# The LSTM weights turned and split one routing later in a graph and mixture-of-experts kernel

**Trace summary.** How to read it: one execution, slowest core, us unless ns; L and a number is a source line. 1 busy time by engine, 2 the same in 40 slices (tenths; PEclk the granted TensorE clock), 3 DMA queues, 4 the chain that set the end, 5 groups by cost and what they waited for, 6 DMA issues and landing times.

```text
span 1303.0 us, 25225 instructions
## 1 busy us (share of the span) xinstructions
PE 1056.5 (81%) x7641; PEld 846.3 (65%) x7641; DVE 743.2 (57%) x2127; ACT 704.7 (54%) x1559; POOL 535.4 (41%) x592
## 2 busy tenths in 40 slices
PE   4798447968999898899888488899698899898940
PEld 3473236867878766778765356778566768797930
DVE  6555788656233746566845855766945467622232
ACT  2476446654465656576646456576556566544410
POOL 6000063775770760000056776000076562176546
PEclk9898758989999999999989799999799999999985
DMA  9312226444332421011215333111122333256532
GB/s 273 125 34 87 56 84 174 102 100 112 100 111 58 102 69 33 25 46 39 61 54 152 106 79 78 29 46 41 34 76 68 76 84 83 70 137 142 137 93 77
DMA packets 180120, 112.45 MB, mean 86 GB/s; under 512 B 105898, under 2 KB 162432, under 8 KB 180000
## 3 DMA queue, kind: packets, MB, share of 16 engines
q1 hardware_dynamic: 159488, 65.06, 19.9%
q0 software_dynamic: 20512, 45.84, 12.3%
HBM read 33.11 MB, written 55.44 MB: 68 GB/s over the span
## 4 chain that ended last, share of the span: by engine, by line
PE 54%; DVE 24%; ACT 7%; POOL 7%; issue 6%; DMA 2%; DVEq 0%; POOLq 0%; ACTq 0%; SPq 0%
PE ps L869 16%; PE ps L853 4%; PE ps L854 4%; PE ps L855 4%; POOL slots_in L660 3%; PE ps L880 3%; POOL arena L675 3%; ACT hid L1218 3%; PE ps L933 3%; PE ps L765 3%; PE ps L935 2%; PE ps L730 2%; PE ps L934 2%; PE ps L905 2%; PE ps L739 2%
## 5 line engine op out<-in xcount | busy, mean ns | idle before, releaser
L675 POOL DMA_INDIRECT arena<-slots_out,slot x256 | 248.9, 972 | 157.0 <-issue 98.6
L660 POOL DMA_INDIRECT slots_in<-hid,slot x208 | 204.2, 982 | 250.3 <-DVE slot L1600 186.8
L1218 ACT ACTIVATE hid<-ps,bsum 128x256 f32<-128x256 f32 (+2 forms) x312 | 155.8, 566 | 127.8 <-PE ps L945 86.4
L853 PE MATMUL ps<-hid,W1h 128*128 128x256 f16 x680 | 190.3, 280 | 15.5 <-DMA hid<-slots_in 14.1
L855 PE MATMUL ps<-hid,W1l 128*128 128x256 f16 x680 | 190.6, 280 | 0.0
L1171 ACT ACTIVATE hid<-ps,eb 128x256 f32<-128x256 f32 x340 | 136.7, 474 | 99.6 <-PE ps L855 95.6
L854 PE MATMUL ps<-hid,W1h 128*128 128x256 f16 x680 | 190.5, 280 | 0.0
L1171 ACT ACTIVATE arena<-ps,eb 128x256 f32<-128x256 f32 x340 | 137.0, 475 | 97.3 <-PE ps L855 95.1
L660 POOL DMA_INDIRECT slots_in<-arena,slot x48 | 47.0, 980 | 342.8 <-DVE slot L1600 329.1
L869 PE MATMUL ps<-W,arena 128*128 x1360 | 168.4, 277 | 9.3 <-DVE hid L1622 9.3
L1622 DVE TENSOR_TENSOR hid<-ps,eb 128x256 f32<-128x256 f32 x170 | 72.0, 423 | 179.4 <-PE ps L869 165.0
(11 more groups left out here) (247 smaller groups left out, 1866.0 us busy)
## 6 DMA issues: line engine op xcount, KB each, us to landing
slots_out<-hid SPq DMA_DIRECT2D x170, 128.0 KB
slots_in<-zero POOLq DMA_DIRECT2D x45, 256.0 KB, 5.9
arena<-in_L_ffn_W SPq DMA_DIRECT2D x16, 256.0 KB, 2.7
arena<-slots_out,slot POOLq DMA_INDIRECT x256
out<-x_tok SPq DMA_DIRECT2D x16, 256.0 KB
slots_in<-hid,slot POOLq DMA_INDIRECT x208, 2.3
hid<-slots_in SPq DMA_TRANSPOSE x170
eb<-in_L_ffn_b SPq DMA_DIRECT2D x2, 512.0 KB, 12.2
```

Of the source, the lines that this page charges most:

```text
L660: pool.indirect_dma_start(slots_in[b], bass.IndirectOffsetOnAxis(ap=slot[:, l, k, t:t + 1], axis=0), lnh[t // 4][:, t % 4, :], None).then_ ...
L675: pool.indirect_dma_start(ygat[:, t % (4 * RINGC), k, :], None, slots_out[inst], bass.IndirectOffsetOnAxis(ap=slot[:, l, k, t:t + 1], axis ...
L853: mm(o, wh, b[:, 0:BLK], start=True, stop=False)
L1218: act.activation(gate[:, gt, 0:w], ps[:, gt, 0:w], ACT.Tanh, scale=(1.0 if gt == 2 else 0.5) / (SC * HSC), bias=bsum[:, (p - 1) * 4 + gt:( ...
```

**Old kernel.**

- time, median of 3 runs: 1306.34 us (1304.53 to 1308.29)
- profiled execution: 1304.75 us, span 1303.0 us
- TensorE matmul busy: 1056.5 us, 81%
- VectorE busy: 743.2 us, 57%
- ScalarE busy: 704.7 us, 54%
- GpSimd busy: 535.4 us, 41%
- chain that ended last: PE 54%, DVE 24%, ACT 7%, POOL 7%, issue 6%, DMA 2%
- mean granted TensorE clock: 0.92 of full speed

**Task.**

```python
x = x + _L0_gnn_ref(_layernorm(x), adj, ...)   # aggregate, two linear layers, batch norms
x = x + _L0_ffn_ref(_layernorm(x), ...)        # experts 128 -> 512 -> 128, top 2 of 8
x = x + _L1_gnn_ref(_layernorm(x), adj, ...)   # two graph products, then four LSTMs
x = x + _L1_ffn_ref(_layernorm(x), ...)        # experts 128 -> 512 -> 128, top 2 of 8

# in _L1_gnn_ref, the LSTM over windows of p = 1..4 tokens; Wih and Whh are [4, 512, 128]
def step(carry, x_t):
    h, c = carry
    g = x_t @ Wih.T + h @ Whh.T + bias
    i, f, gg, o = jnp.split(g, 4, axis=-1)
    c = sigmoid(f) * c + sigmoid(i) * tanh(gg)
    h = sigmoid(o) * tanh(c)
    return ((h, c), None)
```

**Modification.** The step "W" stands in the list of main steps behind the routing of group 1 in place of group 0. The n-th "." of ORDER takes the n-th step of this list, so the 28 steps of group 1's routing each move up by one ".", and W takes the place that the last of them had, between the half blocks of group 0. From there on the plan is the same. The wait ahead of the fourth matrix, which takes over the PSUM bank of the routing's counts, is now for group 1's slots.

```diff
--- before.py
+++ after.py
@@ -129,8 +129,8 @@
             steps += [("GA", u, k), ("H", u, k)]
         return steps + [("T", u)]
 
-    steps = [("A",)] + prep(0) + [("W",)]
-    for i in range(1, NL0):
+    steps = [("A",)] + prep(0) + prep(1) + [("W",)]
+    for i in range(2, NL0):
         steps += prep(i)
     for u in range(UNITS):
         steps += unit(u)
@@ -777,7 +777,7 @@
                     if k >= 4:
                         pe.wait_ge(lstm_low, k - 3)
                     elif k == 3:
-                        pe.wait_ge(slots_ready, 1)
+                        pe.wait_ge(slots_ready, 2)
                     for t in range(4):
                         last = pe.transpose(ps[:, k % 4, t * P:(t + 1) * P], lstm_raw[k][:, t, :], ident[:, :])
                     last.then_inc(lstm_turned, 1)
```

**Estimate beforehand.** The prediction took a chain, not one engine's sum, as the bound: group 0's slots, turning, group 1's routing, slots and first load. 5.9 us and perhaps 0.4 made about 6: 1306.3 - 6 = 1300.3, predicted 1300.5 us, range 1296.5 to 1305.

**Effect.** Run time stayed within half a per cent, down by 0.33%.

The kernel after the change takes 1300.92 us (median of 20 runs, 1297.25 to 1305.16) against 1305.53 us before (20 runs, 1302.1 to 1308.71): a ratio of 0.9967 with a 95% interval of 0.9956 to 0.9977, a gain of 4.6 us. Its profiled execution has a span of 1295.8 us, 7.2 us under that of before. Part of these 7.2 us arose ahead of the change: the last VectorE step of the graph stage, which both kernels reach by the same instructions, started 3.2 us earlier in the trace after.

What follows compares the result with a forecast made beforehand.

Steps and rivals of the forecast that it cites:

- the 6 us promised at the start of group 1: Start of group 1: slots and first block's load come earlier once the turning leaves the chain, 6 us of gain.
- The turning leaves the chain to group 1's slots: Group 1's routing: can start when group 0's slots are written, about 5.9 us earlier; GpSimd and the block's load follow.
- Count and placing ahead of a block's result, 0.4 us more: VectorE: group 1's count and placing fall ahead of the first block's result instead of behind it, perhaps 0.4 us more.
- Group 0 gets 8 us longer and ends 2 us later: TensorE's group 0 work: starts some 6 us earlier, gets some 8 us longer with the turning, ends 2 us later.
- The wait of 10.0 us still covers it: TensorE before group 1's first block: the wait shrinks from 10.0 to about 2 us and still covers group 0's later end.
- a stall of the block pipeline: Group 0's blocks: the turning stalls them, say 16 us, delaying all behind by 2 us, about 1308 us; slower 0.06.
- The gain reaches the end: After group 1's start: order unchanged, chain mostly through TensorE, so the 6 us gain should reach the kernel's end.

Runs made afterwards that it cites:

- the first one here: Kernel after the change with transposes, copies and subtractions of the turning left out, split weights zeroed by GpSimd memsets: 1304.74 us, ratio 0.9999.

**Why the prediction came true, and which of its steps did not.**

The time forecast was 1300.5 us, and 1300.92 was measured; the direction and size came out, but the sum behind it was right in one half only, so that the two lie 0.4 us apart is in part luck: of the 6 us promised at the start of group 1, 1.9 us arrived at its first product, the measured gain is 4.6 us, and the kernel before, measured over 20 runs, was itself 0.8 us faster than the 1306.3 us that the forecast started from.

*The turning leaves the chain to group 1's slots: right, and the main cause.* The kernel got faster because group 1's routing no longer waits behind the turning. The prediction said 5.9 us earlier. In two traces of the kernel after, counted from the end of the graph stage (its last VectorE step, as the start of the kernel varies), GpSimd's first slot write for group 1 came 5.7 and 5.8 us earlier than before. That is where the 4.6 us come from, but it pays only together with the shift of group 1's routing steps: the shift alone took 1304.35 us (0.9991 of before), the turning moved alone 1305.81 us (0.9999), both 1300.92 us (0.9967). With the turning left out of the kernel after and its weights zeroed by DMAs the kernel took 1299.30 us, against 1305.67 before and 1302.11 for the kernel after in the same set of runs: of some 6.4 us that the turning cost in its old place (with the small effect of the shift in it), 2.8 us are still paid in the new one.

*Count and placing ahead of a block's result, 0.4 us more: wrong.* With the steps shifted and the turning left in its old place, the first slot write came 0.2 us later than before, and the interval of the time, 0.9977 to 1.0006 of before, holds no difference. The shift has another effect that the prediction left out: TensorE meets the counting two half blocks earlier, waits 3.7 us for the mask in place of 1.0, and group 0's last result comes 4.7 us later.

*Group 0 gets 8 us longer and ends 2 us later: the sum was short.* In both traces after, the last result of group 0 comes 3.8 us later than before, and the stage is 8.7 us longer, as its first product comes 4.9 us earlier (193.93 - 140.96 against 202.08 - 144.24 us). The turning itself was overrated: a trace without it (weights zeroed by GpSimd), with the shift kept, has the last result 0.8 us earlier than before, so the turning accounts for 3.8 + 0.8 = 4.6 us, less than the 8 of its old place; its 28 transposes took 273 ns each here and 421 ns there. The shift, for which the prediction had no term here, brings the other 4.1 us. This split is good to about 1 us: with the turning in its old place and the steps shifted the stage was 3.6 us longer, and with the turning left out and the weights zeroed by DMAs 3.4 us, there with a wait of 3.4 us ahead of group 0's first product.

*The wait of 10.0 us still covers it: this step failed.* TensorE's wait shrank to 4.3 us, not to 2, and it was not the slack. The load of group 1's first block stands behind the store of group 0's last result in the order of the engine that issues it, and before the change that store went out at 274.30 us, the load at 280.36: 6.1 us. After the change the load follows the store at once (274.86, 275.32 us, 0.5 us apart). So 6.1 - 0.5 = 5.6 us was all that it could come earlier, and the last result's 3.8 us go off that: 1.8 us arrive, of the 6.2 by which the last slot write came earlier. With the load put ahead of that store the first product of group 1 came 5.0 us earlier than before in place of 1.9. With the turning moved but the steps not shifted the last result came 6.3 us later than before, the load 0.7 us later, and the kernel took 1305.81 us, 0.9999 of before (0.9982 to 1.0016): the gain was gone. The prediction had named a stall of the block pipeline as the way to the other side; in that form of the kernel a stall is real, 5.5 us at the fourth matrix, and the two half blocks that the change happens to put ahead of the turning are what hides it.

*The gain reaches the end: nearly, by another sum.* 1.9 us at group 1's first product became 2.8 us at its first result, in both traces, since TensorE's shorter wait (4.3 us, not 10.0) left the clock low for 2.9 us of products in place of 4.8. The Trainium skill, "TensorE: Matmul & The Clock Gate", Part 1, says that a clock gate passes half of the pulses when the array has been idle and all of them once it has been busy; here the granted clock was 0.65 and 0.62 around the long wait, 0.76 and then 1.00 around the shorter, so the trace agrees. The measured gains are 4.6 us, and 3.6 us in a second set of runs (ratios 0.9967 and 0.9969). The 0.8 to 1.8 us between 2.8 and these are not assigned. Behind block 15 low stretches of about 1.7 us each come and go: two traces of the same kernel after the change stood 3.1 and 1.4 us ahead of before at block 25. The same page says that the number of slow products differs between runs of one kernel; these two traces agree, and the trace before has such a stretch too, at 325 to 332 us.

What stays open: with the load put ahead of the last store the kernel took 1301.18 us, no less than after the change, though group 1 started 3.1 us earlier. Its trace shows low stretches of the clock at 297 to 304 and 318 to 325 us that eat most of this; whether they come with the earlier start in every run, or whether the last store, now issued 2.4 us later, has a part, wasn't tried.

**What to carry to other kernels.**

Before you count an engine's wait as slack, look at the engine that issues the transfer it waits for: what stands ahead of that transfer in its own order may leave much less, here 6.1 us of 10.0. That says when the next stage starts; with the load put first it started 3.1 us earlier and the kernel's time did not fall. When work moves out of a chain into a list that fixes the interleaving, look at what shifts with it: the shift lengthened the receiving stage by 4.1 us, and without it the moved work would have waited 5.5 us on its own. And a control that leaves work out needs its trace read too; the first one here, whose stages behind the graph were 7.0 us shorter, measured no gain, as its start was slower by 5.7 us and more.

**What the hardware showed beside this.**

- GpSimd's memset of a 128 x 4096 and a 128 x 3072 tile of 16-bit values (3.54 and 2.68 us) stretched two VectorE tensor_scalar operations from 0.60 to 4.78 us; they ended as the memsets ended. A scalar_tensor_tensor that started 0.8 us into the first memset took its usual 0.75 us. The Trainium skill, "SBUF — State Buffer", in "Who interferes with whom", says that GpSimd and a VectorE operation in a mode that uses two ports exclude each other for a whole instruction, and that an operation with two SBUF inputs is not held by a GpSimd operation that only writes; this trace agrees with both as far as the durations go; it doesn't name the mode in which the tensor_scalar operations ran.
- The start of the kernel varies between runs by more than half of what was to be measured: the graph stage ended between 140.5 and 144.2 us in eight traces, by the same instructions.
- A wait of 1.2 us ahead of group 1 left no slow products (the load put ahead of the last store), waits of 4.3 to 5.2 us left 2.9 to 3.5 us of them, and waits of 10 us left 4.6 and 4.8.
